# A graph network layer: fewer zeros in the front, one addition per pair of edge groups, records loaded eight pairs ahead

**Profiler page.** One profiled execution on the slowest core, in us unless ns is written; L12 is line 12 of the kernel. 1 busy time (PEld: TensorE's weight loads), 2 busy tenths in 40 slices (PEclk: granted clock), 3 DMA queues, 4 the chain that ended last, 5 costly groups with the idle time before them and its releaser, 6 DMA issues.

```text
span 1346.2 us, 30008 instructions
## 1 busy us (share of the span) xinstructions
PE 1220.3 (91%) x6789; PEld 808.5 (60%) x6879; DVE 1120.7 (83%) x2196; ACT 765.6 (57%) x2101; POOL 707.2 (53%) x658
## 2 busy tenths in 40 slices
PE   1787779999984999999999999999999999879998
PEld 1343458888873555555555555555555555459998
DVE  7794679999993899999999999999999998745444
ACT  0232335555543777777777777777777776523332
POOL 1243217777777666666666666666666665500000
PEclk9888879999997999999999999999999999989999
DMA  4667313333332766666666666666666667756300
GB/s 125 225 212 251 115 55 126 117 130 118 118 98 84 202 186 192 194 193 193 193 190 193 185 200 193 192 193 189 195 192 195 192 196 176 153 160 177 110 22 27
DMA packets 122055, 217.29 MB, mean 161 GB/s; under 512 B 20125, under 2 KB 74772, under 8 KB 122010
## 3 DMA queue, kind: packets, MB, share of 16 engines
q0 software_dynamic: 43872, 141.28, 36.3%
q1 hardware_dynamic: 67462, 58.40, 15.0%
q10 hardware_dynamic: 10676, 17.05, 4.2%
HBM read 164.63 MB, written 51.89 MB: 161 GB/s over the span
## 4 chain that ended last, share of the span: by engine, by line
PE 58%; DVE 18%; DMA 15%; issue 4%; POOL 2%; DVEq 1%; ACT 1%; SPq 0%; ACTq 0%; another core or an unknown queue 0%; POOLq 0%
PE ps L1090 13%; PE ps L1100 12%; DMA rec<-records 8%; PE ps L1158 7%; DVE S L873 7%; PE ps L1092 5%; PE ps L1049 4%; PE ps L1103 3%; DMA xh_dram<-S 3%; PE ps L1149 3%; DVE mid L934 3%; PE ps L1104 3%; DMA U_dram<-selb 2%; DVE tiles L885 2%; PE ps L1079 2%
## 5 line engine op out<-in xcount | busy, mean ns | idle before, releaser
L486 POOL DMA_INDIRECT mid<-B_dram,rec x480 | 477.0, 994 | 270.5 <-issue 121.4
L1090 PE MATMUL ps<-A,selT 125*128 x960 | 407.1, 505 | 5.8 <-DVE mid L934 2.5
L934 DVE TENSOR_TENSOR mid<-ps,mid 128x512 f32<-128x512 f32 x480 | 323.6, 688 | 30.7 <-issue 10.6
L1090 PEld LDWEIGHTS ps<-A,selT 125*128 125x128 f32 x960 | 176.6, 190 | 165.2 <-issue 151.9
L1100 PE MATMUL ps<-hid,sel 128*125 128x512 f32 x480 | 258.8, 621 | 0.0
L627 ACT ACTIVATE hid<-mid 128x512 f32<-128x512 f32 x240 | 151.8, 633 | 164.8 <-DVE mid L934 164.8
L472 POOL DMA_INDIRECT records<-mid,block_row x114 | 155.2, 1361 | 71.8 <-DVE mid L866 42.9
L1049 PE MATMUL ps<-tiles,S 125*128 125x208 bf16 x1690 | 156.5, 254 | 17.2 <-issue 9.5
L629 ACT ACTIVATE hid_hi<-mid 128x512 fp32r<-128x512 f32 x240 | 151.4, 631 | 24.2 <-DVE mid L934 13.2
L941 DVE SCALAR_TENSOR_TENSOR hid_lo<-mid,hid_hi 128x512 fp32r<-128x512 f32 x240 | 164.3, 685 | 0.6 <-ACT hid_hi L629 0.4
L1049 PEld LDWEIGHTS ps<-tiles,S 125*128 125x128 bf16 x1690 | 150.2, 98 | 23.4 <-issue 23.0
(11 more groups left out here) (192 smaller groups left out, 1580.3 us busy)
## 6 DMA issues: line engine op xcount, KB each, us to landing
records<-S SPq DMA_DIRECT2D x10, 1584.0 KB, 12.7
rec<-records SPq DMA_DIRECT2D x240, 66.0 KB
mid<-B_dram,rec POOLq DMA_INDIRECT x480, 3.7
B_dram<-rec ACTq DMA_DIRECT2D x25, 250.0 KB
U_dram<-selb ACTq DMA_DIRECT2D x25, 250.0 KB
late<-U_dram SPq DMA_DIRECT2D x25, 250.0 KB
mid<-in_edge_attr_dram SPq DMA_DIRECT2D x28, 117.2 KB
late<-xh_dram SPq DMA_DIRECT2D x25, 125.0 KB
```

What stands on the lines that cost most here:

```text
L486: nc.gpsimd.indirect_dma_start(g[:, s, u, :], None, B_dram[:, :], bass.IndirectOffsetOnAxis(ap=rec_i[:, s, u, 0:1], axis=0)).then_inc(gath ...
L934: v.tensor_tensor(g[:, s, u, :], z_ps[:, u, :], g[:, s, u, :], ALU.add).then_inc(z_summed, 1)
L1090: mm(z_ps[:, u, :], selT[0:NP, b, u, :], A[:, ds(k, 1), n, :].rearrange("p t h -> p (t h)"), start=n == 0, stop=False)
```

**Old kernel.**

- median of 3 runs: 1346.79 us (1344.48 to 1347.44)
- the profiled execution: its time / its span: 1349.17 us / 1346.2 us
- busy, share of the span: PE 91%, DVE 83%, ACT 57%, GpSimd 53%
- DVE busy in the first 100 us: 83.38 us
- chain of waits, by engine: PE 58%, DVE 18%, DMA 15%, issue 4%
- chain, DMA part by line: `rec<-records` 8%, `xh_dram<-S` 3%, `U_dram<-selb` 2%
- writes of zeros (DMA issues): 10 of 1584 KB, 12.7 us from issue to landing
- gathers of `B` rows (DMA issues): 480, 3.7 us from issue to landing

**Reference program.**

```python
h = jnp.maximum(_layernorm(x, axis=-1), 0.0)          # 3125 x 256
node_i, node_j = h[src], h[dst]
msg_input = jnp.concatenate([node_i, node_j, edge_attr_16], axis=-1)
m = jax.nn.relu(msg_input @ mW1 + mb1)                # 53125 x 512
messages = m @ mW2 + mb2
aggregated = jax.ops.segment_sum(messages, src, num_segments=3125)
update_input = jnp.concatenate([h, aggregated], axis=-1)
u = jax.nn.relu(update_input @ uW1 + ub1)
return x + (h + u @ uW2 + ub2)
```

**Modification.** In the front, only pairs that can hold unused slots are zeroed: the last 32 of the table, and the last pair of each of the 25 tiles (found on VectorE, written by 13 transfers of SyncE and 12 of GpSimd). The computation of the tiles' pair counts moves earlier, as do the first two scale computations; the read of the pair order moves behind the second edge group. In the pair loop, `z_ps` has two buffers of two banks each, one 1024-column addition replaces two of 512, records have eight slots (four of them in the weights `w_node`, which the loop doesn't need), and TensorE's sums of a pair come one pair later, all together, the second half first. The gathered rows keep their ring of four.

```diff
+    LOADS = 8
+    MIN_PAIRS = -(-E // PAIR)
-        rec_i = rec[:, :].bitcast(i32).rearrange("p (r u w) -> p r u w", r=RING, u=2)
+        more = w_node[:, :, :].rearrange("p k h -> p (k h)")
+        rec_slot = [rec[:, 2 * REC * i:2 * REC * (i + 1)] for i in range(RING)]
+        rec_slot += [more[:, 2 * REC * i:2 * REC * (i + 1)] for i in range(LOADS - RING)]
...
-        z_ps = ps[:, 0:2, :]
+        z_ps = [ps[:, 0:2, :], ps[:, 4:6, :]]
...
+        def zero_last_pairs(eng, share, first, last):
+            eng.wait_ge(last_pair_set, 1)
+            eng.wait_ge(tail_zeroed, 16)
+            with eng.Fori(first, last) as i:
+                k = eng.value_load(last_pair[0:1, ds(i, 1)], min_val=0, max_val=NPAIR + NT - 1)
+                eng.dma_start(pair_v[ds(k, 1), :, :].rearrange("j p w -> p (j w)"), zero).then_inc(zeroed[share], 16)
...
+            sp.dma_start(pair_v[MIN_PAIRS:NPAIR, :, :].rearrange("j p w -> p j w"),
+                         zero.rearrange("p (o w) -> p o w", o=1).to_broadcast([128, NPAIR - MIN_PAIRS, 2 * REC])
+                         ).then_inc(tail_zeroed, 16)
...
             for t in range(FRONT):
-                if t < ZPARTS:
-                    zero_part(t)
                 turn_over(t)
+                if t == 2:
+                    zero_last_pairs(sp, 0, 0, ZSP)
...
             def load_records(j, s, n):
-                wait(sp, transposed, j - RING + 1)
-                wait(sp, z_summed, 2 * (j - RING + 1))
+                wait(sp, transposed, j - LOADS + 1)
+                wait(sp, z_summed, j - LOADS + 1)
...
             def gather(j, s, n):
                 wait(pool, rec_loaded[s], 16 * n + 16)
                 for u in range(2):
-                    wait(pool, hid_set, 2 * (j - RING) + u + 1)
+                    wait(pool, hid_set, 2 * (j - RING) + 2 - u)
...
-                wait(act, z_summed, 2 * j + 1)
-                a.activation(hid[:, s % 2, :], g[:, s, 0, :], ACT.Relu).then_inc(hid_set, 1)
-                wait(act, z_summed, 2 * j + 2)
-                a.activation(hid_hi[:, s % 2, :], g[:, s, 1, :], ACT.Relu).then_inc(hid_set, 1)
+                wait(act, z_summed, j + 1)
+                a.activation(hid_hi[:, s % 2, :], g[:, s % RING, 1, :], ACT.Relu).then_inc(hid_set, 1)
+                a.activation(hid[:, s % 2, :], g[:, s % RING, 0, :], ACT.Relu).then_inc(hid_set, 1)
...
                 for u in range(2):
-                    wait(dve, gathered[s][u], 16 * n + 16)
-                    wait(dve, z_done, 2 * j + u + 1)
-                    v.tensor_tensor(g[:, s, u, :], z_ps[:, u, :], g[:, s, u, :], ALU.add).then_inc(z_summed, 1)
+                    wait(dve, gathered[s % RING][u], 16 * (LOADS // RING * n + s // RING) + 16)
+                wait(dve, z_done, j + 1)
+                v.tensor_tensor(g[:, s % RING, :, :], z_ps[s % 2], g[:, s % RING, :, :], ALU.add).then_inc(z_summed, 1)
+                if not is_last(j, NPAIR - AHEAD):
+                    one_hots(j + AHEAD, (s + AHEAD) % LOADS, n + (s + AHEAD) // LOADS)
                 if not first:
-                    add_sums(j - 1, (s - 1) % RING, k)
-                if not is_last(j, NPAIR - AHEAD):
-                    one_hots(j + AHEAD, (s + AHEAD) % RING, n + (s + AHEAD) // RING)
+                    add_sums(j - 1, (s - 1) % LOADS, k)
...
                 wait(pe, lhs_set, j + 1)
-                wait(pe, z_summed, 2 * (j - 1) + u + 1)
+                wait(pe, z_summed, j - 1)
...
-                if not (isinstance(j, int) and j < 2):
-                    sums(j - 2, (s - 2) % RING, 1)
                 pre_relu(j, s, 0, k)
                 if not is_last(j, NPAIR - 1):
-                    transposes(j + 1, (s + 1) % RING)
+                    transposes(j + 1, (s + 1) % LOADS)
+                pre_relu(j, s, 1, k)
                 if not first:
-                    sums(j - 1, (s - 1) % RING, 0)
-                pre_relu(j, s, 1, k)
+                    sums(j - 1, (s - 1) % LOADS, 1)
+                    sums(j - 1, (s - 1) % LOADS, 0)
```

More of the change, by code:

```diff
@@ L36, in gnn_layer_kernel @@
     NPAIR = ((E + (BLK - 1) * NT * NG) // BLK + NT * (PBLK - 1)) // PBLK
-    NPAIR += -(NPAIR - 2 * RING) % UNROLL
+    NPAIR += -(NPAIR - 2 * LOADS) % UNROLL
+    MIN_PAIRS = -(-E // PAIR)
     NSLOT = 8
@@ L42, in gnn_layer_kernel @@
     XR = 6
-    ZPARTS = 10
+    ZSP = 13
     FRONT = 14
@@ L104, in gnn_layer_kernel @@
         pair_bucket = sb("pair_bucket", [1, NPAIR], i32)
+        last_pair = sb("last_pair", [1, NT], i32)
         block_row = sb("block_row", [128, NG, 4], i32)
@@ L128, in gnn_layer_kernel @@
         carve = carver(onehot_f)
-        zero = carve(128, 8 * REC)
+        zero = carve(128, 2 * REC)
         src_i = carve(NP, EC).bitcast(i32)
@@ L170, in gnn_layer_kernel @@
         rec = sb("rec", [128, RING * 2 * REC])
-        rec_i = rec[:, :].bitcast(i32).rearrange("p (r u w) -> p r u w", r=RING, u=2)
-        rec_bf = rec[:, :].bitcast(bf16).rearrange("p (r u w) -> p r u w", r=RING, u=2)
+        more = w_node[:, :, :].rearrange("p k h -> p (k h)")
+        rec_slot = [rec[:, 2 * REC * i:2 * REC * (i + 1)] for i in range(RING)]
+        rec_slot += [more[:, 2 * REC * i:2 * REC * (i + 1)] for i in range(LOADS - RING)]
+        rec_i = [r.bitcast(i32).rearrange("p (u f) -> p u f", u=2) for r in rec_slot]
+        rec_bf = [r.bitcast(bf16).rearrange("p (u f) -> p u f", u=2) for r in rec_slot]
         selb = sb("selb", [128, RING, 2, 128], bf16)
@@ L235, in gnn_layer_kernel @@
         zero_set, iota_set, const_set = sem("zero_set"), sem("iota_set"), sem("const_set")
-        zeroed = sem("zeroed")
+        zeroed = [sem(f"zeroed{k}") for k in range(2)]
+        tail_zeroed, last_pair_set = sem("tail_zeroed"), sem("last_pair_set")
         chain = sem("chain")
@@ L254, in gnn_layer_kernel @@
         xh_stored = [sem(f"xh_stored{r}") for r in range(2)]
-        rec_loaded = [sem(f"rec_loaded{r}") for r in range(RING)]
+        rec_loaded = [sem(f"rec_loaded{r}") for r in range(LOADS)]
         gathered = [[sem(f"gathered{r}_{u}") for u in range(2)] for r in range(RING)]
@@ L298, in over_pairs @@
         def over_pairs(eng, step):
-            for j in range(RING):
+            for j in range(LOADS):
                 step(j, j, 0)
-            with eng.Fori(0, (NPAIR - 2 * RING) // UNROLL) as i:
+            with eng.Fori(0, (NPAIR - 2 * LOADS) // UNROLL) as i:
                 for s in range(UNROLL):
-                    step(UNROLL * i + RING + s, s % RING, UNROLL // RING * i + 1 + s // RING)
-            for j in range(NPAIR - RING, NPAIR):
-                step(j, j % RING, j // RING)
+                    step(UNROLL * i + LOADS + s, s, i + 1)
+            for j in range(NPAIR - LOADS, NPAIR):
+                step(j, j % LOADS, j // LOADS)
         def is_last(j, n):
@@ L318, in banks_before @@
             return 2 * s
-        pair_v = records[0:NPAIR * PBLK, :].rearrange("(j b) (h w) -> j (b h) w", b=PBLK, h=2)
+        pair_v = records.rearrange("(j b) (h w) -> j (b h) w", b=PBLK, h=2)
+        def zero_last_pairs(eng, share, first, last):
[4 more added lines that the diff above has]
+                eng.dma_start(pair_v[ds(k, 1), :, :].rearrange("j p w -> p (j w)"), zero).then_inc(zeroed[share], 16)
         @block.sync
@@ L351, in _ @@
                 load_edges(s)
+            sp.wait_ge(zero_set, 1)
+            sp.dma_start(pair_v[MIN_PAIRS:NPAIR, :, :].rearrange("j p w -> p j w"),
+                         zero.rearrange("p (o w) -> p o w", o=1).to_broadcast([128, NPAIR - MIN_PAIRS, 2 * REC])
+                         ).then_inc(tail_zeroed, 16)
             for c in range(KH):
@@ L393, in _ @@
                 sp.wait_ge(scattered[r], 16 * sum(SETS[s] for s in range(NG) if s % 2 == r))
+            sp.wait_ge(U_done, NT)
             def load_records(j, s, n):
-                wait(sp, transposed, j - RING + 1)
-                wait(sp, z_summed, 2 * (j - RING + 1))
-                sp.dma_start(rec[:, s * 2 * REC:(s + 1) * 2 * REC],
-                             pair_v[ds(j, 1), :, :].rearrange("j p w -> p (j w)")).then_inc(rec_loaded[s], 16)
+                wait(sp, transposed, j - LOADS + 1)
+                wait(sp, z_summed, j - LOADS + 1)
+                sp.dma_start(rec_slot[s], pair_v[ds(j, 1), :, :].rearrange("j p w -> p (j w)")).then_inc(rec_loaded[s], 16)
             over_pairs(sp, load_records)
@@ L407, in _ @@
             sp.dma_start(w_upd[:, :, :], upd_dram.rearrange("k p h -> p k h")).then_inc(upd_loaded, 16)
+            sp.wait_ge(transposed, NPAIR)
             sp.dma_start(w_out, uW2.rearrange("(k p) h -> p k h", p=128)).then_inc(upd_loaded, 16)
-            sp.wait_ge(z_done, 2 * NPAIR)
+            sp.wait_ge(z_done, NPAIR)
             for r in range(2):
@@ L456, in _ @@
                     low_A(t - 1)
+                if t == 2:
+                    zero_last_pairs(pool, 1, ZSP, NT)
             pool.wait_ge(rows_set, 1)
```

(105 more changed lines are left out.)

10 lines of the change are left out of this document (removed).

**After the run.** Faster: a run takes 2.6% less time than it did.

The changed kernel takes 1312.62 us (median of 4 runs, 1312.11 to 1314.22) against 1347.12 us for the kernel before beside it; the ratio is 0.9744, 95% interval 0.972 to 0.9768. That is 34.5 us less. The profiled execution took 1314.22 us, its span is 1312.6 us.

What follows compares the result with a forecast made beforehand. DMA stores, then VectorE, were taken to bound the front, and TensorE the pair loop. From 1347 us, 33 less in the front, 14 less in the loop and 1 more in the tail gave 1301 us, range 1280 to 1322.

Steps and rivals of the forecast that it cites:

- three terms: Whole kernel: 33 us less in the front, 14 less in the pair loop, about 1 more in the tail.
- The front: the step that failed: Front: under a quarter of the zero bytes, node tile stores in a few microseconds, 33 us less, wholly on the path.
- VectorE's bound: Front: VectorE, 125 us busy plus some 20 us, lets the first one-hots start at about 147 us instead of 180.
- the 20 us: Front: allowance added to VectorE's busy time for the first input and the gaps between dependent steps.
- the limit right: Pair loop: TensorE is the limit, at 2.99 us a pair on matmuls alone, their number and shapes unchanged.
- the size part luck: Pair loop: loading eight pairs ahead removes most record-load hiccups, 0.08 us a pair, 19 us at best, say 14.
- the single addition gains little on the path: Pair loop: two additions into one save perhaps 0.1 of VectorE's 2.89 us a pair, which only widens slack.
- The tail: mis-sized: Tail: loses about 1 us, as the last sums now precede the counting.
- The way to slower: Pair loop: addition waits for both halves, VectorE serial at 3.3 us a pair, costs 53 us, about 1367; slower 0.03.

**Why the prediction was right about the total, and wrong about the front.**

The prediction was 1301 us, range 1280 to 1322; measured were 1312.6. Its three terms were 33 us less in the front, 14 less in the pair loop, 1 more in the tail; measured were 20.6, 16.9 and 3.9. The front's miss is what the total is off by, and the range was wide enough to hold it.

**The main cause.** About 20 us come from the front and 17 from the loop; the front's gain is mostly order, the loop's is the look-ahead. With the whole front of before and only the new loop the kernel took 1336.2 us. Adding the parts of the front one after another gave 1327.0 (pair counts computed early on VectorE), 1318.3 (the pair order read after the second edge group instead of before the first), 1316.2 (early scales) and 1312.6 us (57 pairs of zeros instead of 240); the first additions of the pair loop started at 436.1, 428.2, 421.4, 418.2 and 416.1 us. Kernels with one and the same front differ by up to 6 us in that mark, so only the first two steps are clear. With everything else new and records loaded only four pairs ahead the kernel took 1325.0 us, and the loop was 15.6 us longer.

**The front: the step that failed.** The prediction said that fewer zeros let the stores of node tiles land sooner, and that this was wholly on the path. The stores did fall from 10.1 to 5.5 us, but it was not wholly on the path: with all the zeros written again and stores of 10 us on the chain, the first one-hots still started at 158.2 us, against 156.9 in the changed kernel and 180.1 before, and the kernel took only 3.6 us more (1316.2 against 1312.6). The sum took the 57 pairs as bytes alone. They have to be issued: twelve from GpSimd in a run from 73.3 to 91.3 us and thirteen from SyncE from 63.2 to 84.4 us, in front of node tile 3, after which ScalarE stood idle for 15.0 us. With the same writes issued two after each node tile, the kernel took 1302.1 us; against that, writing all the zeros cost 14.1 us. So fewer zeros can be worth some 14 us, of which the change as made lost 10.5 again.

With the writes spread the first one-hots started at 146.8 us, next to the 147 that had been worked out as VectorE's bound (125 us busy and 20 added for the first input and gaps). That is part luck. The busy time was read nearly rightly: it was 122.8 us up to that point, and 122.3 before the change. But the 20 us were a guess, 7.0 us of what stood in their place were still waits for x tiles, and the kernel that reached 147 has the reordering too, for which the prediction put down nothing.

**What the prediction passed over.** Two edits that it did not weigh carry most of the front's gain. VectorE's wait for the pair order (9.1 us in the kernel before, just ahead of the first one-hots) was put back alone and cost 7 us. The earlier pair counts look like pure reordering; put back last, they cost some 6 to 8. They change which instructions of GpSimd run beside long ones of VectorE. With the counts late, as before the change, GpSimd's addition of node tile 5 met VectorE's 6.2 us multiplication and took 6.2 us instead of 0.7, and its first subtraction for `A` met a scan and took 4.7 us instead of 1.8. That these overlaps went when the counts moved is shown; that they make up the 6 to 8 us is not, and the chain of waits does not pass through the slow addition: the cause of this part stays open. In the changed kernel itself the multiplication meets the addition of node tile 6 (106.9 us, 6.18 us long), and there the chain does pass through it.

The Trainium skill, "SBUF — State Buffer", section "Who interferes with whom", says that a VectorE instruction with two SBUF inputs contends with a GpSimd instruction that reads SBUF; the Trainium skill, same title, section "Summary: rules for kernel authors", says that the second one to issue then fully blocks until the first finishes. The traces agree: GpSimd's 0.72 us addition, started 0.57 us after the 6.17 us multiplication, lasted 6.19 us.

**The loop: the limit right, the size part luck.** The prediction held TensorE to be the limit, at 2.99 us a pair, with the remaining 0.08 us a pair lost to late record loads, of which 14 us would come back over the 240 pairs. TensorE is the limit, and GpSimd's 64.1 us of waiting for records are gone. But in the middle of the loop a pair went only from 3.075 to 3.042 us: the steps of 3.00 us are still broken once in eight pairs by a gap, which loading earlier does not take away. That makes some 7 us; 7.8 of the 16.9 us came from the last fifteen pairs, where before the change record loads of 4.7 to 5.9 us stood on the chain, and which the prediction did not set apart. That the single addition gains little on the path was right: split in two again, the kernel took 1315.5 us, and the loop was 2.5 us longer.

**The tail: mis-sized.** One microsecond was put down for counting after the last sums; 3.9 were lost. The chain shows where. The load of the update's weights, which waits for the counting, started 0.5 us before the last addition to `S` and now starts 1.3 us after it; it took 8.25 us against 7.01, and the first 32 matmuls behind it 6.70 against 5.96. Why these two took longer was not tried.

**The way to slower.** A serial turn of VectorE of 3.3 us a pair did not come. The addition of a pair did wait for both halves, 62.8 us in all from 440 to 1150 us, some 0.3 us each time, but TensorE stayed busy for 198.3 of 200 us. By the code, the addition only has to be done before the z buffer is used again two pairs later; a single buffer was not tried.

**What to carry to other kernels.**

A transfer that is cheap in bytes still has an issue cost on its engine's queue: 25 writes with addresses read at run time, issued in two runs, cost 10.5 us more here than the same writes spread between the work that stood behind them. When a change reorders a chain with several engines in it, weigh every wait that it moves (a 9.1 us wait stood openly in the trace before), and put parts back one after another, not only one alone: the single removals here added up to some 11 of 20 us. Before pricing look-ahead by the mean pace, see where the hiccups lie: here the middle of the loop gave back 0.03 us a pair and the last fifteen pairs 7.8 us.

**What the runs showed of the hardware.**

GpSimd issued zero writes with an address read from SBUF at mostly one per 1.47 us (0.54 us busy, the rest idle between), SyncE thirteen in 21.2 us.

VectorE's 6.2 us two-input multiplication in f16 held up GpSimd's 0.72 us addition to its own end, and moving a few small instructions of VectorE decided which of GpSimd's instructions it met. A scan with two inputs did the same: a GpSimd addition beside one of 5.46 us took 5.00 us.

In the last 65 us of the pair loop after the change, gathers took longer: medians of 7.9 us (records in the space of the weights) and 6.7 us (records in their own) from issue to landing, against 3.8 over the whole loop. Three of 8.0 to 9.0 us stand on the chain there.

```profile
mid<-B_dram,w_node POOLq DMA_INDIRECT x18, 7.9
...
mid<-B_dram,rec POOLq DMA_INDIRECT x16, 6.7
```

By the reference's inputs 225 of the 240 pairs hold edges (worked out, not read from a run). The last fifteen are all zero, so all 128 rows of such a gather are the same row of `B`. Whether that is the cause was not tried.
